# Four layers on eight cores: another order of score, router and gate products, and the last layer's first chunks split by tile

## The chip, the cores and the metric

The kernel runs on all 8 cores of one Trainium2 chip, one program on each, with no exchange between them. The metric is device time in microseconds of the slowest core. TensorE (PE) multiplies into PSUM, VectorE (DVE), ScalarE (ACT) and GpSimd (POOL) do the rest, SyncE (SP) issues the transfers. The engines run their own instruction lists in order and wait for each other by semaphores.

## The reference, cut to what matters

For each of 4 batches there are 512 rows of 128 features and a context of 32 rows.

```python
x = x + L0_xattn(layernorm(x), ctx, ctx)      # 16 heads of 8; softmax over 32 keys
x = x + L0_ffn(layernorm(x))                  # 8 experts 128->128, top 2, gates normalised
x = x + L1_xattn(ctx, layernorm(x))           # a shift of rows and a convolution of 4 rows to 1
# L1_ffn on layernorm(x): 8 experts, H = 176, top 2 of a softmax
h = silu(einsum('td,edh->eth', xf, w1)) * einsum('td,edh->eth', xf, w3)
y = einsum('eth,ehd->etd', h, w2)
out = sum(expert_weights[:, :, None] * sel, axis=1)
```

## The kernel before, in words

Each core has 256 rows of one batch, as two tiles of 128, HEAD and TAIL; TAIL always goes first (ORDER). All weights are loaded once, by SyncE, in the order of their use. Everything is written out by hand: each engine has one function with its list, and a `wait_ge` before what needs another engine's result.

Where precision matters, an operand is split into a rounded high part and the low rest (both of type fp32r), and a product becomes three passes: high times high, low times high, high times low (`three_passes`, lines 704, 705, 708). Plain f32 products are recorded as two instructions each.

**Attention.** TensorE runs 14 products on zeros (WAKE, line 714), transposes the normalised rows (723), projects keys (726) and queries (730), values (733, 735), and makes high times high products for the maxima (740). VectorE makes the spread high keys (563), the low keys (568), low queries (572) and the maxima (577); GpSimd spreads the low keys (325). The scores come in four chunks of keys and heads: `scores(c)` are three passes over 256 columns, `less_maxima(c)` (752) subtracts the maxima, transposed at 757 and 760. ScalarE takes the exponential (391), TensorE multiplies by the values (773), 4 chunks for 2 tiles. Then come the transpose (789), the residual (`start_output`, 792) and the output projection (796).

**First expert layer.** The centred rows are transposed (813), ScalarE rounds them (364), VectorE makes the low part (478). Router logits are made by products with 8 columns (821, 825), then the experts: half of the experts (512 columns) of one tile in three passes. `route` on VectorE (lines 485 to 530) takes the two largest logits and makes `gate` and `weight`. Experts 0 to 3 are weighed by VectorE (625), 4 to 7 by ScalarE (407) and summed by TensorE with the identity (850); the biases enter by the transposed gates (841, 413, 853).

**Shift and convolution** (858 to 876) add the third residual, x3.

**Last layer.** The expert columns (8 times 176) are 11 chunks of 128. `first(c)` multiplies chunk c by w1 and w3, six passes of 256 columns, into one PSUM bank. Six banks are used in a ring, so chunk 6 waits until VectorE has read the first pair (`gated_ready`). Behind chunk 0 stand the route logits (896). ScalarE applies SiLU per chunk (427), after the exponential of the routing and a table load; VectorE multiplies by the w3 product for a pair of chunks (`gate_in`, 675) and by the gates (`weigh`, 682). For the first six chunks hidden is split by ScalarE (431) and GpSimd (353), and `second(c)` takes three passes; the others take one f32 product (923). The result is copied (438) and stored.

## Time and profile before

| | us |
|---|---|
| two timed runs | 45.49 and 46.51, median 46.0 |
| profiled execution, whole | 45.33 |
| its span, slowest core | 43.5 (cores 43.2 to 43.5) |
| PE busy | 38.0 (87%) |
| DVE busy | 28.8 (66%) |
| POOL busy | 23.6 (54%) |
| ACT busy | 19.6 (45%) |

The span is the time from the first to the last instruction. The granted clock reads 1.00 on seven cores and 0.994 on core 5. A duration of a product contains its latency: passes that follow each other overlap, so the cost of one in a row is the distance of the starts. The profile is of core 2.

### The profile page before, as it was taken

To read this page: it belongs to the slowest core of one execution; us is meant where nothing else is said; L and a number is where in the kernel's file an instruction comes from. 1 tells how busy PE (TensorE), PEld (TensorE's weight loads), DVE (VectorE), ACT (ScalarE), POOL (GpSimd) and SP (SyncE) were. 2 spreads that over 40 slices of the span, in tenths; PEclk is the share of its full clock that TensorE was granted. 3 is DMA by queue.
4 is the path that set the end of the run, shared out by engine and by line. 5 is a ranking of instruction groups with operands and counts; after the bars stand their busy time and mean duration, and the time that the engine had idled before them with its cause. 6 is when DMAs were issued, how large, how long until landed. Compare 5 with 4: busy or idle time off the path is not lost.

```text
span 43.5 us, 796 instructions; the slowest of 8 cores (43.2 to 43.5 us)
## 1 busy us (share of the span) xinstructions
PE 38.0 (87%) x257; PEld 33.7 (77%) x257; DVE 28.8 (66%) x114; ACT 19.6 (45%) x52; POOL 23.6 (54%) x33
## 2 busy tenths in 40 slices
PE   0999897799989999999999996999999999999300
PEld 0999783779969778679998882999999997999000
DVE  2857599873274969999784987269099999940000
ACT  3950272049227083779911005109975998000300
POOL 5706207969990299079974446700880699900000
DMA  0278698999999721000000000000000000000030
GB/s 0 60 211 30 229 265 237 284 326 357 331 305 302 209 80 28 8 0 0 0 0 0 0 0 0 8 0 0 0 0 15 0 0 0 0 0 0 0 118 3
DMA packets 1350, 3.71 MB, mean 85 GB/s; under 512 B 169, under 2 KB 578, under 8 KB 1346
## 3 DMA queue, kind: packets, MB, share of 16 engines
q1 hardware_dynamic: 1346, 3.66, 29.1%
q8 instruction: 2, 0.03, 0.4%
q14 instruction: 2, 0.02, 0.2%
HBM read 3.53 MB, written 0.13 MB: 84 GB/s over the span
## 4 chain that ended last, share of the span: by engine, by line
PE 72%; DVE 8%; DMA 5%; POOL 4%; issue 2%; ACT 2%; POOLq 0%
PE banks L704 8%; PE banks L708 8%; PE banks L705 7%; PE bank L923 5%; DMA x<-x_rows 5%; PE bank L704 5%; PE banks L850 4%; PE banks L773 4%; PE bank L705 3%; PE bank L708 3%; POOL K_all_lo L325 2%; PE banks L874 2%; PE banks L813 2%; DVE K_all_hi L563 2%; PE banks L821 2%
## 5 line engine op out<-in xcount | busy, mean ns | idle before, releaser
L310 POOL TENSOR_TENSOR w_lo<-w_in,w_hi 128x768 fp32r<-128x768 f32 (+1 forms) x5 | 8.6, 1726 | 4.2 <-DVE gate_wide L529 2.5
L306 POOL TENSOR_TENSOR rstd<-mean_var,minus_half 128x1 f32<-128x1 f32 (+1 forms) x7 | 4.0, 571 | 5.2 <-DVE mean_var L461 5.2
L704 PE MATMUL banks<-x1T_hi,w_hi 128*128 128x256 f32 x22 | 6.4, 292 | 0.4 <-ACT x1T_hi L364 0.4
L708 PE MATMUL banks<-x1T_lo,w_hi 128*128 128x256 f32 x22 | 6.2, 284 | 0.0
L705 PE MATMUL banks<-x1T_hi,w_lo 128*128 128x256 f32 x22 | 6.1, 279 | 0.0
L714 PE MATMUL banks<-idle_operand 128*128 128x256 f32 x17 | 4.2, 411 | 1.2 <-DVE idle_operand L534 1.2
L353 POOL TENSOR_TENSOR hidden_lo<-hidden,hidden_hi 128x512 fp32r<-128x512 f32 x3 | 3.8, 1302 | 1.7 <-ACT hidden_hi L431 1.7
L704 PEld LDWEIGHTS banks<-x1T_hi,w_hi 128*128 128x128 f32 x22 | 4.1, 188 | 0.6 <-ACT x1T_hi L364 0.6
L714 PEld LDWEIGHTS banks<-idle_operand 128*128 128x128 f32 x17 | 3.6, 306 | 1.2 <-DVE idle_operand L534 1.2
L675 DVE TENSOR_TENSOR gated<-banks,silu_h 128x512 f32<-128x512 f32 (+1 forms) x6 | 3.7, 638 | 1.1 <-ACT silu_h L427 1.0
L705 PEld LDWEIGHTS banks<-x1T_hi,w_lo 128*128 128x128 f32 x22 | 4.2, 190 | 0.0
L708 PEld LDWEIGHTS banks<-x1T_lo,w_hi 128*128 128x128 f32 x22 | 4.1, 188 | 0.0
L682 DVE TENSOR_TENSOR hidden<-bank,gated 128x512 f32<-128x512 f32 (+1 forms) x6 | 3.8, 639 | 0.1
L427 ACT ACTIVATE silu_h<-banks 128x256 f32<-128x256 f32 x11 | 3.5, 383 | 0.3 <-PE banks L708 0.3
L359 ACT ACTIVATE w_hi<-w_in 128x640 fp32r<-128x640 f32 (+1 forms) x4 | 3.1, 778 | 0.0
L310 POOL TENSOR_TENSOR ffn_lo<-ffn_in,ffn_hi 128x512 fp32r<-128x512 f32 (+1 forms) x2 | 2.7, 1348 | 0.4 <-DVE ffn_hi L586 0.4
L923 PE MATMUL bank<-hidden,w_in 128*128 128x256 f32 x10 | 2.5, 379 | 0.0
L850 PE MATMUL banks<-weighted,diagonals 128*128 128x128 f32 x16 | 2.3, 275 | 0.0
L431 ACT ACTIVATE hidden_hi<-hidden 128x512 fp32r<-128x512 f32 x3 | 1.9, 633 | 0.6 <-DVE hidden L682 0.6
L325 POOL TENSOR_TENSOR K_all_lo<-KT_lo,head_mask 128x512 fp32r<-128x512 f32 x1 | 1.0, 1048 | 2.1 <-DVE KT_lo L568 2.1
L850 PEld LDWEIGHTS banks<-weighted,diagonals 128*128 128x128 f32 x16 | 2.1, 191 | 0.1
L438 ACT ACTIVATE yT<-bank 128x256 f32<-128x256 f32 x1 | 0.4, 385 | 3.8 <-PE bank L923 3.8
(184 smaller groups left out, 100.9 us busy)
## 6 DMA issues: line engine op xcount, KB each, us to landing
w_in<-w_pack SPq DMA_DIRECT2D x3, 704.0 KB, 8.5
ffn_in<-ffn_pack SPq DMA_DIRECT2D x1, 520.0 KB, 5.3
vo_in<-vo_pack SPq DMA_DIRECT2D x1, 256.0 KB, 3.0
conv_w<-conv_pack SPq DMA_DIRECT2D x1, 256.0 KB, 11.5
qk_in<-qk_pack SPq DMA_DIRECT2D x1, 160.0 KB, 2.3
x<-x_rows SPq DMA_DIRECT2D x1, 128.0 KB, 2.1
out<-yT SPq DMA_DIRECT2D x1, 128.0 KB, 2.0
rows<-bias_rows SPq DMA_DIRECT2D x1, 1.0 KB
```

The lines of the kernel that those rows point to most:

```text
L306: pool.tensor_tensor(rstd[:, k, at], mean_var[:, k, at, 1], minus_half[:, at], ALU.pow).then_inc(rstd_ready[k], 1)
L310: pool.tensor_tensor(part[lo][:, at], whole[:, at], part[hi][:, at].bitcast(f32), ALU.subtract).then_inc(low_ready, 1)
L353: pool.tensor_tensor(hidden_p[lo][:, PAIRS[n], :], hidden[:, PAIRS[n], :], hidden_p[hi][:, PAIRS[n], :].bitcast(f32), ALU.subtract).then_i ...
L427: act.activation(silu_h[:, c, :], h_bank(c, 0), ACT.Silu).then_inc(silu_ready, 1)
L675: dve.tensor_tensor(gated[:, PAIRS[n], :], h_banks(PAIRS[n], 1), silu_h[:, PAIRS[n], :], ALU.mult).then_inc(gated_ready, 1)
L682: dve.tensor_tensor(hidden[:, PAIRS[n], :], ps_gate[:, 0:S].unsqueeze(1).broadcast_to([P, width, S]), gated[:, PAIRS[n], :], ALU.mult).the ...
L704: pe.matmul(o, lhs[hi], rhs[hi], start=start, stop=False)
L705: pe.matmul(o, lhs[lo], rhs[hi], start=False, stop=False)
L708: return pe.matmul(o, lhs[hi], rhs[lo], start=False, stop=stop)
L714: pe.matmul(free_bank[:, 0:S], idle_operand[:, 0:P], idle_operand[:, :], start=True, stop=True)
L850: last = pe.matmul(ps_mix[t][:, 0:D], ident, weighted[:, t, e - DVE_E, :], start=(e == DVE_E), stop=(e == E - 1))
L923: pe.matmul(ps_y[:, 0:S], w2_in[:, P * c:P * c + P], hidden[:, c, :], start=False, stop=(c == SECOND[-1])).then_inc(y_psum, 1)
```

## The change

Seven edits. (1) Attention: the high-key passes of a chunk come first, the low-key pass later, chunk 3's scores stand ahead of all `less_maxima`, and the values' projection stands between the two maxima products. (2) One more product on zeros at the start, one new one ahead of the key projection, two instead of one behind the HEAD transpose. (3) Both `start_output` ahead of the HEAD transpose. (4) First expert layer: the first of the expert passes stands between the router products of the two tiles; the gate transposes stand behind all expert passes; ScalarE and TensorE take the gates one expert later; `weight` is made ahead of `gate`, and a memset takes the place of a copy in `route`. (5) VectorE scales TAIL before it centres HEAD in the last normalisation. (6) Last layer: the high products of chunks 0 and 1 are made by tile, TAIL first, then their low pass over both tiles, and the route logits stand behind chunk 1; chunk 1 waits for x3 of HEAD, whose bank it takes; the low part of w1's first piece is made in two halves. (7) `weigh(n)` directly follows `gate_in(n)`.

The core of the diff:

```diff
-    WAKE, STAY = 14, 1
+    WAKE, STAY = 15, 2
...
-            low_part(w1_p, w13_in[:, 0, :], PIECES[0], w1_first_hi, w1_lo)
+            low_part(w1_p, w13_in[:, 0, :], W1_LOW[0], w1_first_hi, w1_lo)
+            low_part(w1_p, w13_in[:, 0, :], W1_LOW[1], w1_first_hi, w1_lo)
...
-                    if turn(t) == 1 and e == DVE_E:
+                    if turn(t) == 1 and e == DVE_E + 1:
...
-                n = step(dve.tensor_copy(largest[k][:, :, 0:TOP], logits[k][:, :, 2 * E:2 * E + TOP]))
+                n = step(dve.memset(logits[k][:, :, 2 * E + TOP:3 * E], -MARK))
...
+            scale_centred(TAIL)
+            dve.wait_ge(var_ready[3], turn(HEAD))
+            centre(1, ps3[HEAD], HEAD)
+            scale_centred(HEAD)
...
             gate_in(0)
+            weigh(0)
             gate_in(1)
-            weigh(0)
+            weigh(1)
...
                 if turn(t) == 1:
+                    keep_clock(bank[5], 1)
                     pe.wait_ge(ld_qk, 16)
...
+            def high_key_scores(c):
+                pe.matmul(ps_scores[c][:, 0:S], group(K_all[hi], c), q_p[hi][:, :], start=True, stop=False)
+                pe.matmul(ps_scores[c][:, 0:S], group(K_all[hi], c), q_p[lo][:, :], start=False, stop=False)
+
+            def low_key_scores(c):
+                pe.matmul(ps_scores[c][:, 0:S], group(K_all[lo], c), q_p[hi][:, :], start=False, stop=False)
...
+            high_logits(TAIL)
+            pe.matmul(ps_experts[TAIL][0][:, :], xT_p[0][hi][:, cols(TAIL)], half_columns(hi, 0), start=True, stop=False)
+            high_logits(HEAD)
...
+            def high_input(c, t):
+
+                for which, (part, low, pieces) in enumerate(first_inputs(c)):
+                    pe.wait_ge(low, 1)
+                    for n, w in enumerate(part):
+                        pe.matmul(h_bank(c, which)[:, cols(t)], w[:, P * c:P * c + P], xT_p[1][hi][:, cols(t)],
+                                  start=(turn(t) == 1 and which + n == 0), stop=False)
+
+            def low_input(c):
+                for which, (part, low, pieces) in enumerate(first_inputs(c)):
+                    last = pe.matmul(h_bank(c, which), part[hi][:, P * c:P * c + P], xT_p[1][lo][:, :], start=False, stop=(which == 1))
+                last.then_inc(h_psum, 1)
...
+            pe.wait_ge(xT_hi[1], turn(TAIL))
+            high_input(EARLY[0], TAIL)
+            pe.wait_ge(x3_ready, TILES)
+            high_input(EARLY[1], TAIL)
+            pe.wait_ge(xT_hi[1], turn(HEAD))
+            for c in EARLY:
+                high_input(c, HEAD)
+            pe.wait_ge(xT_lo[1], TILES)
+            for c in EARLY:
+                low_input(c)
+            route_logits()
+            residual(HEAD)
```

TensorE in the attention, before, from the first score pass to the third chunk (`bank<-q_hi,K_all_lo` is a pass with the low keys, `diagonals,negmax` a transpose of maxima):

```order
L704 MATMUL bank<-q_hi,K_all_hi 128x256 [waits q_lo_s,K_all_lo_s]
L705 MATMUL bank<-q_hi,K_all_lo 128x256
L708 MATMUL bank<-q_lo,K_all_hi 128x256
L757 MATMUL banks<-diagonals,negmax 16x128 [waits negmax_ready]
L704 MATMUL bank<-q_hi,K_all_hi 128x256
L705 MATMUL bank<-q_hi,K_all_lo 128x256
L708 MATMUL bank<-q_lo,K_all_hi 128x256
L760 MATMUL banks<-diagonals,negmax 16x128 [waits negmax_ready]
```

and now:

```order
L756 MATMUL bank<-q_hi,K_all_hi 128x256 [waits q_lo_s]
L757 MATMUL bank<-q_lo,K_all_hi 128x256
L756 MATMUL bank<-q_hi,K_all_hi 128x256
L757 MATMUL bank<-q_lo,K_all_hi 128x256
L767 MATMUL banks<-diagonals,negmax 16x128 [waits negmax_ready]
L756 MATMUL banks<-q_hi,K_all_hi 128x256 [waits KT_lo_s]
L757 MATMUL banks<-q_lo,K_all_hi 128x256
L760 MATMUL bank<-q_hi,K_all_lo 128x256 [waits K_all_lo_s]
L760 MATMUL bank<-q_hi,K_all_lo 128x256
L767 MATMUL banks<-diagonals,negmax 16x128 [waits negmax_ready]
```

The wait for the spread low keys stands six passes and a transpose later.

TensorE at the start of the last layer, before, from the first chunk to the route logits (`x1T` are the normalised rows, transposed):

```order
L704 MATMUL banks<-x1T_hi,w_hi 128x256 [waits w1_lo_s,xT_hi_s1]
L705 MATMUL banks<-x1T_hi,w_lo 128x256
L708 MATMUL banks<-x1T_lo,w_hi 128x256 [waits xT_lo_s1]
L704 MATMUL banks<-x1T_hi,w_hi 128x256 [waits w3_lo_s]
L705 MATMUL banks<-x1T_hi,w_lo 128x256
L708 MATMUL banks<-x1T_lo,w_hi 128x256
L896 MATMUL banks<-ffn_in,xc1T 128x8 [waits xcT_ready]
```

and now its first eight and its last three rows up to the logits; between them stand the eight products of HEAD, in the same form:

```order
L929 MATMUL banks<-x1T_hi,w_hi 128x128 [waits w1_lo_s,xT_hi_s1]
L929 MATMUL banks<-x1T_hi,w_lo 128x128
L929 MATMUL banks<-x1T_hi,w_hi 128x128 [waits w3_lo_s]
L929 MATMUL banks<-x1T_hi,w_lo 128x128
L929 MATMUL banks<-x1T_hi,w_hi 128x128 [waits w1_lo_s,x3_ready]
L929 MATMUL banks<-x1T_hi,w_lo 128x128
L929 MATMUL banks<-x1T_hi,w_hi 128x128 [waits w3_lo_s]
L929 MATMUL banks<-x1T_hi,w_lo 128x128
...
L934 MATMUL banks<-x1T_lo,w_hi 128x256 [waits xT_lo_s1]
L934 MATMUL banks<-x1T_lo,w_hi 128x256 x3
L940 MATMUL banks<-ffn_in,xc1T 128x8 [waits xcT_ready]
```

Ahead of the route logits stood 6 passes; now 16 of half the columns and 4 of all stand there.

## Rows read from the trace of the kernel before

**Rows 1.** The page, part 4: shares of the chain that ended last

```profile
PE 72%; DVE 8%; DMA 5%; POOL 4%; issue 2%; ACT 2%; POOLq 0%
```

**Rows 2.** Waits of PE: waited for, us in total, times, longest

```profile
PE bank L704 <- POOL K_all_lo L325: 0.6, 1, 0.6
```

**Rows 3.** Timeline of PE in the attention: start us, us, instruction, count

```profile
8.79 0.27 PE L760 MATMUL banks<-diagonals,negmax 128*16 128x128 f32 x1
...
9.51 0.47 PE L752 MATMUL bank<-negmaxT,head_rows 128*128 128x256 f32 x2
...
10.40 1.91 PE L773 MATMUL banks<-V_aug,probsT 128*128 128x36 f32 x16
```

**Rows 4.** Timeline of DVE: the maxima of both tiles

```profile
7.07 1.29 DVE L577 TENSOR_REDUCE negmax<-banks 128x16 f32<-128x512 f32 x2
```

**Rows 5.** Timeline of ACT: the first exponentials

```profile
9.90 0.66 ACT L391 ACTIVATE probsT<-bank 128x256 f32<-128x256 f32 x2 [0.54 <-PE bank L752]
```

**Rows 6.** Timeline of PE at the start

```profile
1.19 3.36 PE L714 MATMUL banks<-idle_operand 128*128 128x256 f32 x14 [1.19 <-DVE idle_operand L534]
...
4.13 0.41 PE L714 MATMUL banks<-idle_operand 128*128 128x256 f32 x1
4.68 0.45 PE L723 MATMUL banks<-diagonals,xn 128*128 128x128 f32 x1
```

**Rows 7.** Timeline of core 4 in the attention, PE and DVE

```profile
5.62 1.15 PE L730 MATMUL bank<-x1T,qk_in 128*128 128x128 f32 x4
...
7.62 1.29 DVE L577 TENSOR_REDUCE negmax<-banks 128x16 f32<-128x512 f32 x2
...
9.69 0.47 PE L752 MATMUL bank<-negmaxT,head_rows 128*128 128x256 f32 x2
```

**Rows 8.** Timeline of DVE in the routing of the first expert layer

```profile
17.46 0.16 DVE L505 COPY largest<-logits 128x4 f32<-128x4 f32 x1
```

**Rows 9.** Timeline of PE: the gate transposes of the first expert layer

```profile
18.63 0.38 PE L841 MATMUL banks<-diagonals,gate 128*8 128x128 f32 x2
```

**Rows 10.** Timeline of ACT in the first expert layer

```profile
18.70 0.37 ACT L407 ACTIVATE weighted<-bank,weight 128x128 f32<-128x128 f32 x1 [0.28 <-DVE weight L526]
19.11 0.38 ACT L413 ACTIVATE gate0T<-banks 8x256 f32<-8x256 f32 x1
...
20.14 1.09 ACT L407 ACTIVATE weighted<-banks,weight 128x128 f32<-128x128 f32 x4
```

**Rows 11.** Timeline of ACT: the last layer's input, both tiles

```profile
26.49 0.64 ACT L364 ACTIVATE x1T_hi<-banks 128x128 fp32r<-128x128 f32 x2 [3.00 <-PE banks L813]
```

**Rows 12.** Timeline of PE from the shift to the second products

```profile
21.77 0.39 PE L858 MATMUL banks<-ctx_pad,diagonals 128*128 128x128 f32 x2
21.99 0.39 PE L859 MATMUL banks<-rows,place_conv 128*128 128x128 f32 x2
...
27.18 0.39 PE L704 MATMUL banks<-x1T_hi,w_hi 128*128 128x256 f32 x1 [0.37 <-ACT x1T_hi L364]
...
28.09 0.51 PE L896 MATMUL banks<-ffn_in,xc1T 128*128 128x8 f32 x4
...
29.11 0.28 PE L704 MATMUL banks<-x1T_hi,w_hi 128*128 128x256 f32 x1
...
31.38 0.28 PE L708 MATMUL banks<-x1T_lo,w_hi 128*128 128x256 f32 x1
...
32.43 0.28 PE L704 MATMUL banks<-x1T_hi,w_hi 128*128 128x256 f32 x1
...
36.56 0.28 PE L708 MATMUL bank<-hidden_lo,w_hi 128*128 128x256 f32 x1
36.89 0.36 PE L704 MATMUL bank<-hidden_hi,w_hi 128*128 128x256 f32 x1
```

**Rows 13.** Timeline of ACT and DVE: SiLU and the first two products with it

```profile
30.86 1.49 ACT L427 ACTIVATE silu_h<-banks 128x256 f32<-128x256 f32 x5
...
31.55 1.29 DVE L675 TENSOR_TENSOR gated<-banks,silu_h 128x512 f32<-128x512 f32 x2 [1.02 <-ACT silu_h L427]
```

More of the change, by code:

```diff
@@ L159, in block_program @@
         logits = [sb(f"logits{k}", [P, TILES, 3 * E]) for k in range(2)]
-        largest = [sb(f"largest{k}", [P, TILES, E]) for k in range(2)]
         marked = [sb(f"marked{k}", [P, TILES, 2 * E]) for k in range(2)]
@@ L660, in _, with scale_centred @@
             variance(3, HEAD, moments(3, ps3[HEAD], HEAD))
-            dve.wait_ge(var_ready[3], turn(HEAD))
-            centre(1, ps3[HEAD], HEAD)
-            for t in ORDER:
+            def scale_centred(t):
                 k = NORM[1]
@@ L730, in _, with maxima @@
                 pe.matmul(ps_q[t][:, 0:P], Wq, x1T[:, cols(t)], start=True, stop=True).then_inc(q_psum, 1)
+            def maxima(t):
+                pe.wait_ge(q_hi, turn(t))
+                pe.matmul(ps_max[t][:, :], q_p[hi][:, cols(t)], flat(K_all[hi][:, :, :]), start=True, stop=True
+                          ).then_inc(max_psum, 1)
+            pe.wait_ge(K_all_hi, 1)
+            maxima(TAIL)
             pe.wait_ge(ones_ready, 1)
@@ L751, in less_maxima @@
-            def less_maxima(c):
-                pe.matmul(ps_scores[c][:, 0:S], flat(head_rows[:, H4 * c:H4 * c + H4, :]), negmaxT[:, :],
-                          start=False, stop=True).then_inc(e_psum, 1)
-            scores(0)
-            pe.wait_ge(negmax_ready, turn(TAIL))
-            pe.transpose(ps_maxT[TAIL][0:H, 0:P], negmax[:, TAIL, :], ident).then_inc(maxT_psum, 1)
-            scores(1)
-            pe.wait_ge(negmax_ready, turn(HEAD))
-            pe.transpose(ps_maxT[HEAD][0:H, 0:P], negmax[:, HEAD, :], ident).then_inc(maxT_psum, 1)
@@ L761, in _, with group @@
-            scores(2)
+            maxima(HEAD)
+            def group(w, c):
+                return flat(w[:, H4 * c:H4 * c + H4, :])
+            def high_key_scores(c):
[3 more added lines that the diff above has]
+                pe.matmul(ps_scores[c][:, 0:S], group(K_all[lo], c), q_p[hi][:, :], start=False, stop=False)
@@ new lines, in less_maxima, with transposed_maxima @@
+            def less_maxima(c):
+                pe.matmul(ps_scores[c][:, 0:S], group(head_rows, c), negmaxT[:, :], start=False, stop=True).then_inc(e_psum, 1)
+            def transposed_maxima(t):
+                pe.wait_ge(negmax_ready, turn(t))
+                pe.transpose(ps_maxT[t][0:H, 0:P], negmax[:, t, :], ident).then_inc(maxT_psum, 1)
+            pe.wait_ge(q_lo, TILES)
+            high_key_scores(0)
+            high_key_scores(1)
+            transposed_maxima(TAIL)
+            pe.wait_ge(KT_lo, 1)
@@ L762, in _ @@
+            high_key_scores(2)
+            pe.wait_ge(K_all_lo, 1)
+            low_key_scores(0)
+            low_key_scores(1)
+            transposed_maxima(HEAD)
+            low_key_scores(2)
+            pe.wait_ge(V_ready, 1)
+            high_key_scores(3)
+            low_key_scores(3)
             pe.wait_ge(head_rows_ready, 1)
             pe.wait_ge(maxT_ready, TILES)
-            less_maxima(0)
-            less_maxima(1)
-            less_maxima(2)
-            pe.wait_ge(V_ready, 1)
@@ L768, in _ @@
-            scores(3)
-            less_maxima(3)
+            for c in range(NC4):
+                less_maxima(c)
             def values(c, t):
@@ L799, in _ @@
             start_output(TAIL)
+            start_output(HEAD)
             attention_transposed(HEAD)
             attention_output(TAIL)
-            start_output(HEAD)
             attention_output(HEAD)
@@ L831, in experts @@
                 three_passes(ps_experts[t][half][:, :], [a[:, cols(t)] for a in xT_p[0]],
-                             [w[:, XW // 2 * half:XW // 2 * (half + 1)] for w in ffn0_p]).then_inc(expert_psum, 1)
-            experts(TAIL, 0)
+                             [half_columns(part, half) for part in (hi, lo)]).then_inc(expert_psum, 1)
+            pe.matmul(ps_experts[TAIL][0][:, :], xT_p[0][lo][:, cols(TAIL)], half_columns(hi, 0), start=False, stop=False)
+            pe.matmul(ps_experts[TAIL][0][:, :], xT_p[0][hi][:, cols(TAIL)], half_columns(lo, 0), start=False, stop=True
+                      ).then_inc(expert_psum, 1)
             experts(TAIL, 1)
@@ L838, in _ @@
             experts(HEAD, 0)
+            experts(HEAD, 1)
             pe.wait_ge(gate_ready[0], 1)
@@ L842, in _ @@
             last.then_inc(gateT_psum, 1)
-            experts(HEAD, 1)
             pe.wait_ge(ld_be, 16)
@@ L904, in first @@
                     pe.wait_ge(gated_ready, (c - 2 * len(RING)) // 2 + 1)
-                for which, (part, low) in enumerate(((w1_p, w1_lo), (w3_p, w3_lo))):
-                    for n, p in enumerate(PIECES):
+                for which, (part, low, pieces) in enumerate(first_inputs(c)):
+                    for n, p in enumerate(pieces):
                         if p.start == P * c:
                             pe.wait_ge(low, n + 1)
-                    last = three_passes(h_bank(c, which), [w[:, P * c:P * c + P] for w in part], [a[:, :] for a in xT_p[1]],
-                                        low_ready=xT_lo[1] if c + which == 0 else None)
+                    last = three_passes(h_bank(c, which), [w[:, P * c:P * c + P] for w in part], [a[:, :] for a in xT_p[1]])
                 last.then_inc(h_psum, 1)
```

37 lines of the change are left out of this document (14 added, 23 removed).

## The prediction

> **What bounds the kernel now.** I read the chain of waits first: TensorE holds 72% of the span and no other engine more than 8% [rows 1]. So a change pays where TensorE stands idle with nothing behind it, and costs where it adds products. TensorE's list of waits has one large gap inside the program, 0.6 us before the first score product, for the low part of the keys [rows 2]. The timelines of single engines then give the two other things that matter: how long after the maxima the value products can start, and how little slack lies between the SiLU chain and chunk 6 of the last layer.
>
> The profiled execution took 45.33 us with a span of 43.5, so 1.83 us lie around the span; the two timed runs (45.49 and 46.51) have a median of 46.0, 0.7 above it. I sum against 45.33.
>
> **Attention.** The four high-key score products of chunks 0 and 1 no longer wait for the low keys. TensorE then is not late for the second transposed maximum; it waits for VectorE. In the trace the HEAD maxima are transposed only at 8.79, behind scores [rows 3], though the two reductions run from 7.07 to 8.36 [rows 4]. From there to the first `less_maxima` it is 0.72 us (8.79 to 9.51), to the exponential another 0.39 (9.90 [rows 5]). Without other edits the transpose would start near 8.42 and all would move by 0.37. Against it stand the idle products. From 1.19 to 4.13 they step by 0.23, twice what such a pass takes later: the 1.2 GHz level, though the granted clock reads 1.00. The fifteenth of WAKE would start at 4.36 and be out of the way at 4.6, before the first transpose at 4.68 [rows 6]: nothing. The one ahead of the key projection and the second of STAY push keys and queries by 0.11 to 0.23 each; VectorE's queue is unbroken from the keys to the maxima, so the first passes through whole, about 0.15. The transpose then starts near 8.58 and `less_maxima` near 9.27. As the scores of chunk 3 now lie ahead, the value products start once the first exponential is done, 9.27 + 0.39 + 0.36 + 0.05 = 10.07, against 10.40 [rows 3]: 0.33 gained. That is this core. On core 4 the short passes came later: its query products still took 1.15 us for four records, its reductions started at 7.62 and its `less_maxima` at 9.69 [rows 7]: there VectorE, not the low keys, is already the limit, and two more slow idle products (0.23 each, partly hidden) bring `less_maxima` to about 9.95 and the values to 9.95 + 0.80 = 10.75, where 9.69 + 0.89 = 10.58 is what it has by the distance of 9.51 to 10.40: 0.2 lost. The slowest core sets the time. Ends -0.33 and +0.2; I take **-0.15**, nearer the core the profile is of, which shares the longest span. Moving `start_output(HEAD)` ahead fills a hole and is worth nothing: the HEAD transpose waits for VectorE either way.
>
> **First expert layer.** One 512-column pass goes between the router products, where TensorE waits for ScalarE; it costs the HEAD logits about 0.05 and takes 0.23 out of the block behind. VectorE's memset in place of the copy is independent of the maxima and half as long, so MATCH, which follows a copy of 0.16 [rows 8], starts some 0.09 sooner; `weight` ahead of `gate` gains nothing more since `scaled` is its limit. But the gate transposes move from 18.63 [rows 9] to behind the last three expert passes, each 512 columns and so 0.23: 18.63 + 3 x 0.23 - 0.23 for the pass done early + 0.07 for the rest = 19.16, results at 19.55. ScalarE's gate0T, now its third piece, starts at 19.57 where it started at 19.11, and six weighted pieces at 0.25 follow where seven did [rows 10]: the last ends at 21.45 instead of 21.23. TensorE used it at 21.77 - 0.22 = 21.55 [rows 12], with 0.32 of slack; now its products wait behind gate0T and the mix of HEAD ends about 0.08 later. With less ahead of it on VectorE, I take **+0.05**, ends -0.1 and +0.2. GpSimd's split of the w1 low part in two halves is done 9 us before use: nothing.
>
> **Last layer.** Chunks 0 and 1 had 12 passes of 256 columns, two products each, before HEAD and TAIL were split. Now 16 passes of 128 columns and 4 of 256 stand ahead of the route logits, where 6 stood. The TAIL part can start when its ScalarE piece is done, 26.49 + 0.32 [rows 11], so near 26.86; before, the start was 27.18. VectorE's new order brings TAIL's xn forward but pushes HEAD's centring by 0.13, and the GpSimd power for HEAD, not VectorE, sets HEAD's xn: no gain there. What does a 128-column pass of this type cost? The trace has none. The nearest row with full stationary loads and short moving parts is that of the value products, 16 in 1.91 us with the last one's tail [rows 3]: 0.11 to 0.12 each with only 36 columns. A 256-column pass steps by 0.114 (20 steps from 29.11 to 31.38) to 0.118 (35 from 32.43 to 36.56 [rows 12]). So the load binds and I take 0.115, with 0.12 more for the first one after a wait (it lasts 0.39 against 0.28 [rows 12], and its successor comes a hundredth later still):
> 26.86 + 0.12 + 16 x 0.115 + 4 x 0.115 = 29.28. The route logits started at 28.09 [rows 12], so they start **1.19 later**. Chunk 2 starts only 0.41 later, since its predecessors are the same work plus eight loads (0.92) minus the earlier start and the restart.
>
> What waits on the logits? VectorE's routing, then the exponential, then a table load, then the first SiLU at 30.86, then `gate_in(0)`, which ends at 31.55 + 0.68 = 32.23 [rows 13]. Chunk 6 needs it, because it reuses that bank, and started at 32.43 [rows 12]: 0.2 us of slack. Shifted by 1.19 the product is there at 33.42, TensorE at 32.43 + 0.41 = 32.84. So a **new wait of 0.6** appears ahead of chunk 6: its start moves by 33.45 - 32.43 = 1.02, and the first pass after a wait costs 0.09 more. Behind it, the wait for the second hidden low part goes: from 36.56 to 36.89 it is 0.33 where 0.12 would do, and the next pass lasts 0.36 against 0.28 [rows 12], 0.30 in all; the new VectorE order (weigh right after each gate_in) makes hidden earlier relative to SiLU, and GpSimd has room. Late next would be the weigh of chunk 10, 0.3 us ahead of its use. Last layer: 1.02 + 0.09 - 0.30 = **+0.81**.
>
> Sum: 45.33 - 0.15 + 0.05 + 0.81 = 46.04, so **46.0 us**; the forecast's own range is 45.7 to 46.4.
>
> **Rivals.**
> - *Long passes (slower).* A 128-column pass of this type may run as the plain f32 products do, whose 128 columns step by 0.22 (21.77 to 21.99 [rows 12]). Then 16 passes take 3.52: logits at 26.86 + 0.12 + 3.52 + 0.46 = 30.96, 2.87 late; chunk 6 is late by 2.70, and 2.70 + 0.09 - 0.30 = 2.49 gives 47.7. It decides from a step of 0.13: each hundredth above 0.115 adds 0.16 us, and 0.015 brings the sum past 46.24. For it: the kernel feeds 256 or 512 columns in all other large products of this type. Against: nothing in the rows asks for four reads of a rounded operand. 0.22.
> - *Short passes.* If loads hide behind each other, 128 columns cost half of 256, 0.058. Then the logits start at 28.37, 0.28 late; chunk 6 moves by 0.11, with 0.09 and -0.30 the layer gives -0.10, and the whole 45.1. Against: 0.11 to 0.12 for 36 columns. 0.12. The Trainium skill says so in part ("TensorE: Matmul & The Clock Gate", Back-to-back issue gap: a stream of load and product pairs with N=128 runs at about 81 ns each); by that figure the layer would be an estimated +0.26 and the time 45.5. The value products speak against it here, with 0.11 to 0.12 us each at 36 columns.
> - *The long-pass level lasts.* The slowest core is one like core 4, and the added idle products cost their full 0.23 twice: attention +0.2 to +0.4 instead of -0.15, 46.4 to 46.6. 0.12.
> - *No new wait*, the attention gain whole, and something saved that I don't see: 44.9 or less. The 0.2 us of slack at chunk 6 speaks against. 0.06.
> - The forecast: 0.48.
>
> The range leaves out the last rival and little of the first: 45.1 to 47.8. About 2% (0.9 us, below 44.4 or above 46.24) is what a measurement of this kernel can tell. Faster: the fourth rival's lower half and what I overlooked, 0.07. Slower: long passes 0.22, the third rival 0.12, the upper part of the forecast's range 0.06, together 0.40. Same: 0.53.
>
> **What would show it.** The step between starts of the 128-column products (0.115, 0.22 or 0.06). The start of the route logits (29.3, less what attention gained). TensorE's waits: the one on the low keys gone, a new one of about 0.6 on VectorE's `gated` ahead of chunk 6, none before the second hidden part. `less_maxima` 0.24 earlier on a core whose passes shorten early. gate0T as ScalarE's third piece after a wait of 0.3. The prediction is wrong if the value products don't start earlier while the low-key wait is gone, or if chunk 6 finds its bank free.

## The result and the profile after

The changed kernel takes 47.65 us (median of 11 runs, 47.5 to 47.92) against 45.49 (10 runs, 45.41 to 46.51): a ratio of 1.046, 95% interval 1.043 to 1.049. It is slower by 2.2 us, where the likeliest case said 46.0. Ratios here compare undisturbed executions, while medians hold all of them; this matters where single cores come late, as told below.

The profiled execution took 47.58 us with a span of 45.8. The list of cores of the kernel after (span, mean granted clock) shows that one core differs from the rest:

```profile
core 1: 45.8 us, clock 0.963
core 2: 44.4 us, clock 1.000
core 3: 44.0 us, clock 1.000
core 4: 44.5 us, clock 1.000
core 7: 44.9 us, clock 1.000
```

The chain of waits [rows 1] and the granted clock in 40 slices, from the page of the kernel after (of core 1):

```profile
PE 73%; ACT 9%; DVE 6%; issue 4%; POOL 2%; POOLq 0%; ACTq 0%
...
PEclk9999999999975589999999999999999999999999
```

The same core in stretches of 1 us of the kernel after; the columns are the busy shares of PE, PEld, DVE, ACT and POOL, then the granted clock, the DMA share and GB/s:

```profile
12.00:13.00 1.00, 0.90 (x9) 0.82 (x9) 0.83 (x4) 0.00 (x0) 1.00 (x2) 1.00 1.08 310
13.00:14.00 1.00, 1.00 (x8) 1.00 (x6) 0.26 (x1) 0.28 (x1) 0.50 (x1) 0.53 0.89 304
14.00:15.00 1.00, 1.00 (x5) 0.77 (x5) 0.49 (x2) 0.90 (x2) 0.00 (x0) 0.50 0.96 327
15.00:16.00 1.00, 1.00 (x6) 1.00 (x6) 0.78 (x4) 0.00 (x0) 0.08 (x1) 0.50 0.69 261
16.00:17.00 1.00, 0.84 (x5) 0.60 (x4) 0.29 (x2) 0.23 (x2) 1.00 (x2) 0.77 0.07 25
```

TensorE is granted 1.2 GHz, half its clock, from about 13.1 to 16.5 us, though it was busy before (0.88 to 1.00 in each of the five stretches ahead). Below this is called the fall. In each of 12 executions of this kernel at least one core shows it (20 cores in all, mean clock 0.963, spans 45.5 to 46.1); the others lie between 43.8 and 45.1. The kernel before shows such a core in 3 of its 95 executions beside the experiments.

The timeline of PE on core 1 of the kernel after shows what stands ahead of it, and five products on zeros inside it, which take 1.39 us here and 0.84 on core 3:

```profile
9.58 0.28 PE L760 MATMUL banks<-q_hi,K_all_lo 128*128 128x256 f32 x1
9.84 0.47 PE L763 MATMUL bank<-negmaxT,head_rows 128*128 128x256 f32 x2
10.15 0.40 PE L763 MATMUL banks<-negmaxT,head_rows 128*128 128x256 f32 x2
10.67 1.98 PE L790 MATMUL banks<-V_aug,probsT 128*128 128x36 f32 x16
...
15.23 1.39 PE L720 MATMUL bank<-idle_operand 128*128 128x256 f32 x5
```

In the kernel before, the scores of chunk 3 filled the time up to the value products. Now two holes stand there: 9.58 to 9.84, and from the last `less_maxima` (some 10.27) to 10.67, ahead of 2 us of products with 36 columns. Only the second is new: ahead of the first `less_maxima` the kernel before has one too, from 9.13 to 9.51 on core 2.

To see the rest, take a core without that stretch. The timeline of PE on core 3 of the kernel after, answering [rows 3, 9, 12]:

```profile
9.28 0.47 PE L763 MATMUL bank<-negmaxT,head_rows 128*128 128x256 f32 x2
...
13.92 0.84 PE L720 MATMUL bank<-idle_operand 128*128 128x256 f32 x5
...
18.66 0.39 PE L714 MATMUL banks<-ffn_lo,x0T_hi 128*128 128x512 f32 x1
18.89 0.38 PE L869 MATMUL banks<-diagonals,gate 128*8 128x128 f32 x2
19.11 0.66 PE L877 MATMUL banks<-weighted,diagonals 128*128 128x128 f32 x4
19.79 0.49 PE L880 MATMUL banks<-be_pad,gate0T 128*128 128x128 f32 x2
...
26.80 0.33 PE L929 MATMUL banks<-x1T_hi,w_hi 128*128 128x128 f32 x1
26.97 0.27 PE L929 MATMUL banks<-x1T_hi,w_lo 128*128 128x128 f32 x1
...
28.53 0.27 PE L929 MATMUL banks<-x1T_hi,w_lo 128*128 128x128 f32 x1
28.64 0.68 PE L934 MATMUL banks<-x1T_lo,w_hi 128*128 128x256 f32 x4
29.16 0.51 PE L940 MATMUL banks<-ffn_in,xc1T 128*128 128x8 f32 x4
...
32.77 0.28 PE L714 MATMUL banks<-x1T_lo,w_hi 128*128 128x256 f32 x1
33.37 0.38 PE L710 MATMUL banks<-x1T_hi,w_hi 128*128 128x256 f32 x1 [0.32 <-DVE gated L681]
```

And ScalarE and VectorE of the same core and kernel, answering [rows 10, 13]:

```profile
18.57 0.63 ACT L410 ACTIVATE weighted<-bank,weight 128x128 f32<-128x128 f32 x2 [0.29 <-DVE weight L528]
19.37 0.37 ACT L416 ACTIVATE gate0T<-banks 8x256 f32<-8x256 f32 x1 [0.17 <-PE banks L869]
...
32.63 0.69 DVE L681 TENSOR_TENSOR gated<-banks,silu_h 128x512 f32<-128x512 f32 x1 [1.07 <-ACT silu_h L430]
```

Set side by side with core 3 of the kernel before, by the starts of the same products, this gives a table of stages (us):

| core 3 | before | after | |
|---|---|---|---|
| first `less_maxima` starts at | 9.43 | 9.28 | -0.15 |
| to the first value product | 0.90 | 0.83 | -0.07 |
| to the first router product | 5.17 | 5.27 | +0.10 |
| to the shift (ctx_pad) | 6.20 | 6.41 | +0.21 |
| to TAIL's transpose of the last layer | 4.35 | 4.37 | +0.02 |
| to the route logits | 1.96 | 3.00 | +1.04 |
| to the first product with hidden | 7.87 | 7.73 | -0.14 |
| to the start of the last f32 products | 3.31 | 3.02 | -0.29 |
| these start at | 39.19 | 39.91 | +0.72 |

The distances are the same on the other cores within 0.12, but on core 1 of the kernel after, where values to router take 6.52 instead of 5.27: the half clock costs this core 1.25. A second thing differs between cores. Cores 0, 6 and 7 have their first `less_maxima` at 10.00 to 10.08, where the latest of before had 9.69 [rows 7]. So the start of the last f32 products moved by 0.72 and 0.73 on cores 3 and 5, by 0.89 and 1.08 on cores 4 and 2, and by 1.34, 1.35 and 1.60 on cores 0, 6 and 7. Two rows of the timeline of PE on core 6 of the kernel after show where this begins: the two products on zeros behind the HEAD transpose take 0.77 there and 0.48 on core 3, so the half rate of the start lasts longer, and each added product costs its full step of 0.22.

```profile
5.58 0.77 PE L720 MATMUL banks<-idle_operand 128*128 128x256 f32 x2
...
10.08 0.47 PE L763 MATMUL bank<-negmaxT,head_rows 128*128 128x256 f32 x2
```

### The profile page after: what moved, and what is told of

The parts are those of the page before. It is cut to its first block, busy times and chain, and to the rows that moved or that the text cites. A ratio compares the mean times of both kernels' runs of the same rounds, so it can differ in the third digit from the quotient of the medians.

```text
span 45.8 us, 819 instructions; the slowest of 8 cores (44.0 to 45.8 us)
## 1 busy us (share of the span) xinstructions
PE 40.6 (89%) x268; PEld 36.7 (80%) x268; DVE 28.7 (63%) x112; ACT 19.4 (42%) x52; POOL 23.7 (52%) x34
## 4 chain that ended last, share of the span: by engine, by line
PE 73%; ACT 9%; DVE 6%; issue 4%; POOL 2%; POOLq 0%; ACTq 0%
PE banks L720 10%; PE bank L966 5%; PE banks L790 4%; PE banks L929 4%; PE banks L710 4%; PE banks L711 4%; PE banks L714 3%; PE banks L877 3%; ACT L430 3%; PE bank L720 3%; PE banks L813 3%; POOL rstd L308 2%; PE bank L710 2%; PE bank L711 2%; PE bank L714 2%
## 5 line engine op out<-in xcount | busy, mean ns | idle before, releaser
L312 POOL TENSOR_TENSOR w_lo<-w_in,w_hi 128x384 fp32r<-128x384 f32 (+2 forms) x6 | 8.7, 1458 | 5.8 <-DVE gate_wide L532 3.6
L720 PE MATMUL banks<-idle_operand 128*128 128x256 f32 x20 | 5.4, 428 | 1.2 <-DVE idle_operand L537 1.2
L710 PE MATMUL banks<-x1T_hi,w_hi 128*128 128x256 f32 x18 | 5.3, 293 | 0.3 <-DVE gated L681 0.3
L720 PEld LDWEIGHTS banks<-idle_operand 128*128 128x128 f32 x20 | 4.5, 318 | 1.2 <-DVE idle_operand L537 1.2
L711 PE MATMUL banks<-x1T_hi,w_lo 128*128 128x256 f32 x18 | 5.0, 279 | 0.0
L714 PE MATMUL banks<-x1T_lo,w_hi 128*128 128x256 f32 x18 | 5.0, 278 | 0.0
L710 PEld LDWEIGHTS banks<-x1T_hi,w_hi 128*128 128x128 f32 x18 | 3.4, 188 | 0.5 <-DVE gated L681 0.5
L711 PEld LDWEIGHTS banks<-x1T_hi,w_lo 128*128 128x128 f32 x18 | 3.4, 188 | 0.0
L459 DVE BATCH_NORM_STATS2 bn<-banks 128x6 f32<-128x128 f32 x4 | 1.2, 299 | 2.1 <-PE banks L813 1.4
L790 PEld LDWEIGHTS banks<-V_aug,probsT 128*128 128x128 f32 x16 | 1.9, 191 | 0.3 <-ACT probsT L394 0.3
```

The lines of the kernel that those rows point to most:

```text
L312: pool.tensor_tensor(part[lo][:, at], whole[:, at], part[hi][:, at].bitcast(f32), ALU.subtract).then_inc(low_ready, 1)
L710: pe.matmul(o, lhs[hi], rhs[hi], start=start, stop=False)
L711: pe.matmul(o, lhs[lo], rhs[hi], start=False, stop=False)
L714: return pe.matmul(o, lhs[hi], rhs[lo], start=False, stop=stop)
L720: pe.matmul(free_bank[:, 0:S], idle_operand[:, 0:P], idle_operand[:, :], start=True, stop=True)
```

## The experiments

A is the changed kernel, B the kernel before. "Clean" cores are those with a mean granted clock of 0.99 or more that are not late; a late core has such a clock and yet a span 1 to 2 us above the rest (44.3 us or more for B and for what has B's last layer). Distances are those of the table. B was run beside each group: 45.54 (7 runs), 45.61 (17), 45.51 (30), 46.46 (24) and 46.63 (17) for the five groups, each on another chip. A was not run again beside them; its 47.65 is that of the result.

### Group one: what lets the clock fall, and what the last layer costs

**e1_attn_back**: A with the order of scores and maxima of B.

```diff
-            high_key_scores(0)
-            high_key_scores(1)
-            transposed_maxima(TAIL)
...
+            scores(0)
+            pe.wait_ge(negmax_ready, turn(TAIL))
...
+            scores(3)
+            less_maxima(3)
```

> The changed kernel with the score and maxima order of before, all else as changed. Theory A (in the changed attention TensorE has less to do between 9 and 13 us, so that on one core or more of every execution its clock falls to the 1.2 GHz level from 13 to 16.4 us): no core with a mean granted clock near 0.963, slowest core 44.9 at most, time 46.5. Theory B (the clock falls because of the added products on zeros at the start, or by another edit): still a core at 0.963 and a time of 47.6 or more. Theory C (the clock is chance, the last layer makes it slower): 47.6 or more, clock as it falls.

Measured 46.65 (46.54 to 46.72), ratio 1.026 [1.022, 1.030]. No core has the fall in 4 executions, spans 44.1 to 44.9. The new order of the attention brings the fall.

**e2_last_back**: A with the last layer's first chunks and route logits as in B.

```diff
-            for c in EARLY:
-                high_input(c, HEAD)
...
-                low_input(c)
-            route_logits()
+            for c in range(NCH):
                 first(c)
+                if c == 0:
+                    route_logits()
```

> The changed kernel with the last layer's first chunks and route logits as before. Theory A: the last layer costs 0.8 us on every core whatever its clock; undisturbed cores come to 43.2 to 44.0 instead of 44.0 to 44.8, a core at 0.963 stays in most executions with 45.0, time 46.8. Theory C: the fall of the clock goes too, time 45.5 or less. Theory D (the last layer change costs nothing, all of the loss is ahead of it): 47.6.

Measured 46.63 (46.47 to 46.85), ratio 1.023 [1.018, 1.029]. The fall stays in 4 of 4 executions (10 cores, spans 44.6 to 45.1), the clean cores are at 42.8 to 44.0, their median 1.25 below that of A (the cores with the fall lie 0.9 below those of A, the time 1.0). The wait ahead of chunk 6 is gone.

**e3_fill**: A with three products on zeros in the two holes.

```diff
+            keep_clock(bank[5], 1)
             pe.wait_ge(head_rows_ready, 1)
             pe.wait_ge(maxT_ready, TILES)
             for c in range(NC4):
                 less_maxima(c)
+            keep_clock(bank[5], 2)
```

> The changed kernel with three products on zeros in the two new holes of the attention: one ahead of the first less_maxima, two between the last one and the value products. Theory A: the clock holds on all or most cores, slowest core 44.9, time 46.6. If the hole at the values is not what matters: a core at 0.963 stays, 47.6. Theory B: 47.6.

Measured 46.64 (46.57 to 46.71), ratio 1.027 [1.022, 1.031]; no core with the fall in 4 executions. The timeline of PE on core 0 of e3_fill shows the holes filled and the value products not delayed (0.84 behind the first `less_maxima`, as in A):

```profile
9.72 0.28 PE L720 MATMUL banks<-idle_operand 128*128 128x256 f32 x1
9.85 0.48 PE L763 MATMUL bank<-negmaxT,head_rows 128*128 128x256 f32 x2
10.17 0.40 PE L763 MATMUL banks<-negmaxT,head_rows 128*128 128x256 f32 x2
10.41 0.40 PE L720 MATMUL banks<-idle_operand 128*128 128x256 f32 x2
10.69 1.98 PE L792 MATMUL banks<-V_aug,probsT 128*128 128x36 f32 x16
```

So 1.0 us of the loss is the clock's, and three products without any use give it back.

**e4_idle_back**: A with the products on zeros at the start as in B.

```diff
-    WAKE, STAY = 15, 2
+    WAKE, STAY = 14, 1
...
-                    keep_clock(bank[5], 1)
```

> The changed kernel with the products on zeros at the start as before (14, none ahead of the key projection, 1). Theory A: the clock still falls on a core or more; cores on which the first products run at the 1.2 GHz level for long gain 0.3 to 0.5, so undisturbed cores lie at 43.8 to 44.4, slowest 45.4, time 47.2. Theory B: no core at 0.963, time 46.2.

Measured 47.86 (47.34 to 48.03), ratio 1.050 [1.043, 1.057]: no faster than A, where theory A said 47.2 and theory B 46.2. The fall came in 3 of 5 executions. In 4 of 5 a core of another kind was the slowest. Its line in the list of cores of e4_idle_back:

```profile
core 4: 46.1 us, clock 1.000
```

and PE of that core and kernel:

```profile
8.75 0.41 PE L755 MATMUL bank<-q_hi,K_all_hi 128*128 128x256 f32 x1
8.96 0.41 PE L756 MATMUL bank<-q_lo,K_all_hi 128*128 128x256 f32 x1
...
10.95 0.28 PE L755 MATMUL banks<-q_hi,K_all_hi 128*128 128x256 f32 x1
11.07 0.28 PE L756 MATMUL banks<-q_lo,K_all_hi 128*128 128x256 f32 x1
```

Steps of 0.21 up to 10.7 us and 0.12 after it: here the half rate of the start [rows 6] lasts more than 5 us longer than on core 2 of the kernel before, whose product on zeros at 5.25 already takes 0.36, and the granted clock reads 1.00 all the while. Its first `less_maxima` starts at 11.44, on the others at 9.08 to 9.51. No other late core was traced; in the runs below late cores are known by their spans alone.

### Group two: both causes together, and each alone on B

**e5_last_back_fill**: e3_fill and e2_last_back together. 

> The changed kernel with the last layer as before and the three products on zeros in the attention. If the clock (theory A) and the last layer are the two causes and add up, all cores hold their clock and lie at 42.8 to 43.8; time 45.5, the same as before. If they do not add up (a third cause): 46.0 or more.

Measured 45.55 (45.24 to 45.86, 12 runs), ratio 1.000 [0.998, 1.003]. The two causes add up to the whole loss. That this version only equals B, though the order of the attention should gain, is a balance. On seven cores of eight its route logits start 0.2 to 0.7 later than B's (the start products and the gates), while from the logits to the last f32 products it takes 10.74 where B takes 11.18 (core 3). In that stretch the two differ by edit 7, `weigh` right behind `gate_in`. The same 0.4 stands between e7_last_only (B's order on VectorE, 3.43 in the last stage on core 0) and e3_fill (3.03). Edit 7 alone on B was not run.

**e6_attn_only**: B with A's order of scores and maxima alone, nothing filled. 

> The kernel before with the changed score and maxima order alone. Theory A: one core or more of every execution at 0.963 and 1.1 to 1.5 us longer; the others gain 0.2 to 0.3 (42.9 to 43.3); time 46.5. If the order alone is harmless and only harms together with the added products at the start or the moved start_output: no core at 0.963, time 45.2.

Measured 46.64 (46.21 to 46.99), ratio 1.021 [1.014, 1.028]. The fall in 6 of 6 executions (21 cores, 43.9 to 44.6), the clean ones 42.8 to 43.3 with a median of 43.0, 0.4 below B's. In 3 of the 6 a late core (45.1 or 45.2) was the slowest and the time 46.89 to 46.99; the other three took 46.21 to 46.39, some 0.7 above B: the cost of the fall less the gain of the order. The order alone gives what it should, and pays for it with the clock.

**e7_last_only**: B with A's order of the last layer's first chunks and logits alone. 

> The kernel before with the changed first chunks of the last layer alone. The late route logits cost what the prediction summed, 1.02 + 0.09 - 0.30 = 0.8: time 46.3, all clocks held, chunk 6 waiting for gated. If the wait for the second hidden low part stays, as VectorE has the old order: 46.6.

Measured 46.52 (46.37 to 46.59), ratio 1.022 [1.019, 1.026]; no fall, cores 44.1 to 44.8. TensorE's waits of e7_last_only show both waits at once, the new one and the old one on the low part of hidden, since VectorE's order is still B's:

```profile
PE banks L705 <- DVE gated L676: 0.4, 1, 0.4
PE bank L705 <- POOL hidden_lo L354: 0.2, 1, 0.2
```

**e8_logits_first**: e3_fill with the same products, but the route logits behind chunk 0.

```diff
-            for c in EARLY:
-                high_input(c, HEAD)
-            pe.wait_ge(xT_lo[1], TILES)
-            for c in EARLY:
-                low_input(c)
-            route_logits()
+            high_input(EARLY[0], HEAD)
+            pe.wait_ge(xT_lo[1], TILES)
+            low_input(EARLY[0])
+            route_logits()
+            high_input(EARLY[1], HEAD)
+            low_input(EARLY[1])
```

> The changed kernel with the three products on zeros in the attention, and the route logits moved up behind chunk 0 (HEAD's high products and the low pass of chunk 0, then the logits, then the rest of chunk 1). No product less than with the change. If the lateness of the logits is the cost (a chain over SiLU to chunk 6): logits 0.7 us sooner, no wait ahead of chunk 6, 0.6 less than without this edit (46.64), so 46.0. If the eight more loads are the cost: unchanged, 46.6.

Measured 45.96 (45.83 to 46.07), ratio 1.009 [1.006, 1.013]: 0.68 less than e3_fill with not one product fewer. TensorE's waits of e8_logits_first hold no `gated`:

```profile
PE banks L720 <- DVE idle_operand L537: 1.2, 1, 1.2
PE banks L831 <- DVE xc L468: 0.2, 1, 0.2
```

So most of what the last layer costs comes from the lateness of the logits. The rest (0.4 to e5_last_back_fill) fits the eight more loads, which stand ahead of the logits (2.32 from the transpose instead of 1.95) and were not tested apart.

### Group three: the gates, one early chunk, the start

**e9_gates_back**: e5_last_back_fill with the gate transposes, ScalarE's gate0T and its products where B has them. 

> The kernel with the last layer as before and three products on zeros in the attention (e5), and with the gate transposes ahead of the last expert passes and the gates' copy and product behind the first weighted expert again. In e5 ScalarE waits 0.16 to 0.21 us for the gate transposes. If that wait is the price of the moved transposes: 0.1 to 0.15 less than e5, 45.4. If TensorE's order hides it: the same as e5, 45.5.

Measured 45.63 (45.49 to 45.94), ratio 1.005 [1.003, 1.007]. No gain. Router to shift takes 6.46 us, as long as in A. Group five tells why.

**e10_early_one**: e9_gates_back, but chunk 0 made by tile as in A, with the logits behind it. 

> As the kernel with the gate transposes of before and the three products (e9), but with chunk 0 alone split by tile, the route logits behind it, chunk 1 whole. Eight loads for chunk 0 instead of four cost 0.44 us, the start 0.32 to 0.37 sooner gives most of it back, the logits keep their time: 0.0 to 0.1 more than e9, 45.4 to 45.5. If the early start were worth its loads: 45.2 or less.

Measured 45.65 (45.02 to 45.72), ratio 1.002 [0.999, 1.006]: the start 0.4 earlier, paid with four loads, is worth nothing.

**e11_start_back**: e9_gates_back with the products on zeros at the start as in B. 

> As e9, with the products on zeros at the start as in the kernel before (14, none, 1). Theory: the added ones delay keys and queries by 0.1 to 0.4 us, most on cores whose passes run at the 1.2 GHz level for long, and do nothing for the time otherwise: 45.2, faster than before by 0.6 to 0.9%. Rival: they keep some core from staying at the 1.2 GHz level until 10 us, as core 4 did in e4 (46.1 us at a mean clock of 1.000): in half of the executions a core of 45 us or more, median 45.9 or more.

Measured 46.76 (45.18 to 47.13, 12 runs). In 8 of 12 executions one to three cores are late and take 44.9 to 45.4; the other four executions lie at 45.18 to 45.44, with a ratio of 0.997 [0.994, 1.000]. B beside it has a late core in 7 of 30, e9_gates_back in none of 12. The products at the start cost some 0.2 us (45.63 against those four) and keep the cores together.

### Group four: which hole, and how many products at the start

**e12_hole_values**: A with the two products ahead of the value products only. 

> The changed kernel with two products on zeros between the last less_maxima and the value products alone, none ahead of the first one. If that hole is what lets the clock fall: no core at 0.963, 46.6. If the one ahead of less_maxima counts as much: a core at 0.963 in some or all executions, 47.6.

Measured 46.74 (46.61 to 46.74), ratio 1.024 [1.018, 1.030]; no fall in 4 executions. Filling the hole ahead of the value products is enough.

**e13_stay_one**: e5_last_back_fill with one product behind the HEAD transpose (STAY = 1). 

> As the kernel with the last layer of before and three products on zeros in the attention (e5), with one product on zeros behind the HEAD transpose instead of two. If the second one is not needed to bring the clock up: no core above 44.4, time 45.4, 0.1 to 0.2 less than e5. If it is: executions with a core near 45 at a mean clock of 1.000, a median of 46 or more.

Measured 45.58 (45.34 to 47.19), ratio 0.999 [0.994, 1.003]; a late core in 3 of 12 executions, in none of 12 with two (e5_last_back_fill, on another chip, where B had 3 in 17; here B had one in more than half). On this difference alone little can rest.

**e14_no_key_product**: e5_last_back_fill without the product ahead of the key projection. 

> As e5 without the product on zeros ahead of the key projection, two behind the HEAD transpose. If this one is not needed: no core above 44.4 and 45.4, as keys come 0.1 to 0.2 sooner. If it is: executions with a core near 45 at a mean clock of 1.000, a median of 46 or more.

Measured 45.50 (45.31 to 47.4), ratio 0.995 [0.991, 0.998]; a late core in 4 of 12. Slightly faster when no core is late; that one is late more often than with all products is again read against e5_last_back_fill on another chip.

### Group five: the middle

The stage table leaves 0.21 us between the router and the shift which e9_gates_back did not give back. Its trace has the gate transposes waiting for VectorE's `gate`, which A makes behind `weight`.

**e15_gate_first**: e5_last_back_fill with `gate` ahead of `weight`, transposes late as in A.

```diff
+                    dve.tensor_tensor(gate[k][:, :, :], picked[k][:, :, :], bc(inv[k][:, :]), ALU.mult).then_inc(gate_ready[k], 1)
                     after(m)
                     dve.tensor_tensor(weight[:, :, :], scaled[:, :, :], bc(inv[k][:, :]), ALU.mult).then_inc(weight_ready, 1)
-                    dve.tensor_tensor(gate[k][:, :, :], picked[k][:, :, :], bc(inv[k][:, :]), ALU.mult).then_inc(gate_ready[k], 1)
```

> The attention and start products of the changed kernel with the three filling products, the last layer as before, and in the routing of the first expert layer gate ahead of weight again; gate transposes stay behind all expert passes. Theory M (the middle is set by ScalarE's chain: routing, weighted pieces, gate0T, weighted pieces): weight comes 0.07 us sooner after scaled, but gate0T still waits for its transposes behind the expert passes, so from the first router product to the shift it stays 6.43 us and the time 45.55. Rival N (the distance grew because the memset or the pass between the router products delays the logits): also 6.43; tells nothing apart alone.

Measured 45.66 (45.38 to 45.98), ratio 0.997 [0.991, 1.002]; router to shift 6.42 to 6.46, as in A.

**e16_gate_first_back**: the same with the transposes where B has them. 

> As the run before, with the gate transposes and gate0T where they were before the change; the expert pass between the router products stays. Theory M: gate0T follows the first weighted piece with no wait, ScalarE's last piece ends some 0.25 us sooner, TensorE runs unbroken from the experts to the shift: 6.20 us from the first router product to the shift, time 45.3. Rival N: still 6.4, time 45.6.

Measured 45.49 (45.0 to 45.66, 6 runs), ratio 0.989 [0.979, 1.000]. Router to shift 6.17 to 6.18 on all 8 cores. ScalarE on core 5 of e16_gate_first_back: gate0T follows its first piece with no wait.

```profile
18.75 0.37 ACT L410 ACTIVATE weighted<-bank,weight 128x128 f32<-128x128 f32 x1 [0.22 <-DVE weight L529]
19.12 0.37 ACT L416 ACTIVATE gate0T<-banks 8x256 f32<-8x256 f32 x1
```

**e17_pass_back**: the same, and the expert pass behind the router products again. 

> As the run before, with the expert pass back behind the router products too (only the memset of the routing differs in this layer from the kernel before). Theory M: the same 6.20 us, 45.3 to 45.4, since the pass then lies in the unbroken block instead of the hole between the router products; if that hole was worth something it is up to 0.23 slower than the run before. Rival N: 6.2 here alone, 45.35, while the run before has 6.4.

Measured 45.43 (45.11 to 47.1, 6 runs), ratio 0.987 [0.976, 0.998]. Router to shift 6.16 to 6.20 on the cores without a fall: the moved pass is worth nothing in time. But in 2 of 6 executions cores had the fall, later than in A. Core 2 of e17_pass_back in stretches of 1 us, columns as above:

```profile
16.00:17.00 1.00, 0.96 (x7) 0.74 (x7) 0.71 (x4) 0.79 (x3) 1.00 (x2) 1.00 0.04 12
17.00:18.00 1.00, 1.00 (x5) 0.81 (x6) 0.90 (x7) 0.28 (x1) 1.00 (x2) 0.61 0.08 16
18.00:19.00 1.00, 1.00 (x4) 0.81 (x3) 0.96 (x11) 0.75 (x2) 0.18 (x1) 0.50 0.03 8
19.00:20.00 1.00, 1.00 (x3) 0.78 (x3) 0.64 (x4) 0.16 (x2) 0.64 (x1) 0.50 0.00 0
20.00:21.00 1.00, 1.00 (x6) 0.65 (x4) 0.01 (x1) 0.30 (x1) 1.00 (x2) 0.68 0.00 0
```

The half clock starts at 17.2, behind the router's products with 8 columns and the hole of 0.2 us between them, which the moved pass fills in the others. Router to shift takes 7.74 on this core, so the fall costs 1.56 here. The eleven kernels that fill the value products' hole and keep the moved pass show no fall in 102 executions. B, which has no pass in that place either, had the fall in 2 of 17 executions beside this group. Six executions of e17_pass_back are few, though: that the pass guards the clock there is likely, not shown.

## Why the prediction failed

**The sum came out on two cores of eight, and by luck.** It was -0.15 + 0.05 + 0.81 = +0.71, and cores 3 and 5 have +0.72 and +0.73. The other cores at full clock have +0.89 to +1.60, and the slowest core sets the time. On core 3 all three terms were off and cancelled.

*Attention.* "I take -0.15", with 9.27 and 10.07 expected for `less_maxima` and the values: 9.28 and 10.11 on core 3, 9.20 and 10.03 on core 5, a gain of 0.22 and 0.38 for the values. The low-key wait went and VectorE became the limit as told. But core 2, from which the sum was read, has 9.58 and 10.41 and gains nothing, and on cores 0, 6 and 7 the same rows stand at 10.00 to 10.08 and 10.83 to 10.91, later than before by 0.4 to 0.6 and 0.4 to 0.5. With the same order of scores but B's start (e6_attn_only) all cores have `less_maxima` at 9.05 to 9.52, with the added products (e5_last_back_fill) at 9.14 to 10.01. So the added products do it, at half rate, as the third rival said, and by more than the +0.2 that was my bound. The step that failed here is "I take -0.15, nearer the core the profile is of": the sign of this term depends on the core, and the slowest core counts. e3_fill, which has this but not the fall, measured 46.64, close to the 46.4 to 46.6 of the third rival.

*First expert layer.* The term of +0.05 failed by the "0.32 of slack" that TensorE's products were to have. From values to shift it is +0.31 (11.37 to 11.68 on core 3). Of it 0.07 lie in the value products (1.98 against 1.91), 0.03 between them and the router, 0.21 behind the router. In the kernel before, TensorE runs unbroken from the experts to the shift [rows 9, 12]; now it waits for gate0T, which ends at 19.74, and its next product starts at 19.79. I had said "`weight` ahead of `gate` gains nothing more": it also costs something, since `weight` waits for `scaled` either way (0.28 behind it instead of 0.21 with `gate` in between), and `gate` comes later. e15, e16 and e9 show that the order and the place of the transposes take 0.25 only together: 6.42 and 6.46 for e15 and e9, 6.17 for e16. The moved pass, which I let shorten the block by 0.23, gives nothing (e16 against e17).

*Last layer.* Right in mechanism, too large by 0.2. The 128-column pass steps by 0.111 (15 steps from 26.97 to 28.64), where I took 0.115 and the rivals 0.22 and 0.058. The Trainium skill ("TensorE: Matmul & The Clock Gate", Back-to-back issue gap) gives about 81 ns for a pair of load and product with N=128; the measured step is 0.111, so the trace does not agree and the measurement decides. The route logits start at 29.16 against 28.01 on this core, 1.15 later, of which 0.11 comes from the stages ahead, so 1.04 where I said 1.19. The new wait ahead of chunk 6 is there (0.60 between starts of which 0.32 shows as waiting), its start moved by exactly 1.02, though with 0.11 from earlier stages in it, and the second wait for hidden's low part went (-0.29, predicted -0.30). In all +0.61 (1.04 - 0.14 - 0.29) instead of +0.81. e8_logits_first shows that the lateness of the logits, not the loads, makes most of it.

**What was missing is a term for the granted clock.** I took the clock of the kernel before (1.00 on seven cores) as given. But the change opens a hole of 0.3 to 0.4 us right ahead of 2 us of thin products; I counted it as a gain ("the value products start once the first exponential is done") and never asked what the scores of chunk 3 had been doing there. With 8 cores and the slowest one counting, a fall that hits one or two cores sets the time of every execution: +1.0 us by e1_attn_back and e3_fill, and e12_hole_values puts it down to this hole. Had there been a rival "the clock falls behind the thinned stretch", it would have been at 46.0 + 1.0 = 47.0. The remaining 0.65 is that of the cores with `less_maxima` at 10.0, since e3_fill, without the fall, has 46.64 where the sum said 46.0. So the forecast failed in two steps: it took the clock as fixed, which cost 1.0 us, and it took the attention term of a good core, which cost about 0.6. The slack of the gates' chain was a third, hidden in the sum by the last layer, which was summed 0.2 too high.

**The rival of long passes** named 47.7, and 47.65 was measured; no part of it happened. The range of 45.1 to 47.8 holds the time only because it was stretched for that rival. The likeliest case, within 2% of before, was wrong.

**Does a version beat both?** e16_gate_first_back has the new order of the attention with its holes filled, B's order of gates and of TensorE's last layer, edit 7 and the start products: 45.49 against 46.63 for B beside it, where B had a core of 44.3 us or more in 14 of 17 executions and e16 in none of 6. Where no core is late it is about 1% ahead, and its interval touches 1.000. e14_no_key_product is 0.5% ahead then. So the gain over B is small in the good executions, and larger in how seldom a core comes late; how often that happens to B varied from 1 of 7 to some 14 of 17 between the groups. The groups ran on different chips; whether the chip or something else makes it vary stays open. Edits 3 and 5 and the memset are in every version made from A and were not tested alone.

## What to carry to other kernels

Before a reordering takes work out of the stretch ahead of thin products, ask what that work did for the clock, and where a wait would open, put a product or two on zeros in it. Look at the granted clock of every core, not of the profiled one, and read the sum from the core that is worst off for each term. When an operation is moved behind a block, follow who waits for its result two engines on: logits, gates and transposes are small for TensorE and the head of a chain for the others. And compare stages by the distance between the same two products on each core: it shows terms that cancel in the sum.

## What the runs showed of the hardware

- TensorE's clock can fall to the 1.2 GHz level in the middle of the program while the engine is busy (stretches of 1 us at 0.53, 0.50, 0.50 and 0.77), after a hole of 0.3 to 0.4 us and 16 products with 36 columns. It did so in 12 of 12, 4 of 4, 6 of 6 and 3 of 5 executions of the four kernels with that hole, on one to seven cores of eight, and in none of 4 with two products on zeros in it (e12_hole_values). It costs a core 1.25 us in A, e2_last_back and e4_idle_back, 0.9 to 1.0 in e6_attn_only, where the stage behind it is 0.2 shorter, and 1.56 at its later place in e17_pass_back.
- TensorE can run at half rate on a single core up to 10.7 us, while the granted clock reads 1.00; only the steps (0.21 instead of 0.12) tell (core 4 of e4_idle_back). More products on zeros at the start made late cores rarer: on one chip 8 of 12 executions with B's start (e11) against none of 24 with all of them (e9, e10), on another 14 of 17 for B (in two of these a core had the fall too) against none of 18 (e15, e16). With one product removed it was 3 and 4 of 12, on a third chip.
- A product with 128 columns of this type and its own load steps by 0.111 us, with 256 columns by 0.114 to 0.118 [rows 12]: half the columns save next to nothing.
